# Eight experts after a small vision tower: outputs of one expert and the first layer of the next in turns

### What is the reference?

```python
xn2 = _layernorm(x, norm2_w, norm2_b).reshape(-1, C)        # 784 x 192
top_vals, top_idx = jax.lax.top_k(xn2 @ w_gate, 2)
gates = jax.nn.softmax(top_vals, axis=-1)
gates_full = zeros((T, 8)).at[arange(T)[:, None], top_idx].add(gates)
def body(acc, p):                                           # all 8 experts, all tokens
    w1, bb1, w2, bb2, g = p                                 # 192 x 768, 768, 768 x 192, 192, 784
    h = jax.nn.gelu(xn2 @ w1 + bb1, approximate=False)
    return (acc + g[:, None] * (h @ w2 + bb2), None)
```

### Which lines change?

Activations get two sets of buffers (the second in memory that attention has left). TensorE takes turns: one or two chunks of the next expert, then one group of outputs of this one. The three products of 192 rows are laid into 5 blocks of 128 rows (4.5 are needed, the half left over holds low x low). The outputs are three matmuls of 192 columns into one sum, over four banks, and one gated add. The weights of layer one and two have loads and splits of their own. Gate transposes and `b2` stand behind the first expert's first layer.

```diff
-        w1_s = [sb(f"w1s_{i}", [EK, 2, 2, HID], F16) for i in range(2)]
+        w1_s = [sb(f"w1s_{i}", [128, 5, HID], F16) for i in range(2)]
+        CHUNKS = [range(2 * g, 2 * g + 2) for g in range(5)] + [range(10, 11), range(11, 12)]
...
             def hidden(i, s, chunks):
...
-                    terms = [(wp, xp, c) for c in range(2) for wp, xp in ((0, x_h), (0, x_l), (1, x_h))]
-                    for m, (wp, xp, c) in enumerate(terms):
-                        mm = pe.matmul(PS[n % 4][:, 0:HT], w1_s[s][:, wp, c, 128 * hc:128 * hc + 128],
-                                       xp[:, c, h * HT:h * HT + HT], start=(m == 0), stop=(m == 5))
+                    for m, xp in enumerate((x_a, x_b, x_c, x_a, x_b)):
+                        mm = pe.matmul(PS[n % 4][:, 0:HT], w1_s[s][:, m, 128 * hc:128 * hc + 128],
+                                       xp[:, h * HT:h * HT + HT], start=(m == 0), stop=(m == 4))
                     mm.then_inc(e_h, 1)
...
+            def outputs(i, s, g):
+                if g == 0:
+                    pe.wait_ge(m_w2, i * 4 + (s * 2 + 2))
+                    pe.wait_ge(e_low, i * (4 * HC) + (s * 2 * HC + 2 * HC + 4))
+                pe.wait_ge(e_yc, i * (2 * NG) + (s * NG + g + 2))
+                o, gt = PS[4 + g % 4][0:GT, 0:E], slice(g * GT, g * GT + GT)
+                for hc in range(HC):
+                    pe.matmul(o, hid_h[s][:, hc, gt], w2_s[s][:, hc, 0, :], start=(hc == 0), stop=False)
+                    pe.matmul(o, hid_h[s][:, hc, gt], w2_s[s][:, hc, 1, :], start=False, stop=False)
+                    mm = pe.matmul(o, hid_l[s][:, hc, gt], w2_s[s][:, hc, 0, :], start=False, stop=(hc == HC - 1))
+                mm.then_inc(e_y, 1)
+
+            def both(i, s):
                 for g in range(NG):
...
+                    hidden(i + s, 1 - s, CHUNKS[g])
+                    outputs(i, s, g)
+
+            hidden(0, 0, range(8))
+            pe.wait_ge(t_gate, 1)
...
+            hidden(0, 0, range(8, 2 * HC))
             pe.wait_ge(t_gtc, 1)
...
+            with pe.Fori(0, NE // 2 - 1) as i:
+                both(i, 0)
+                both(i, 1)
+            both(NE // 2 - 1, 0)
+            for g in range(NG):
+                outputs(NE // 2 - 1, 1, g)
...
+            def gated(i, s, g):
+                gate_e = gate_s[:, g, bass.ds(i * 2 + s, 1)]
+                dve.wait_ge(e_yc, i * (2 * NG) + (s * NG + 4))
+                dve.wait_ge(e_y, i * (2 * NG) + (s * NG + g + 1))
+                dve.scalar_tensor_tensor(h_tok[:, g, :], PS[4 + g % 4][0:GT, 0:E], gate_e, h_tok[:, g, :],
+                                         ALU.mult, ALU.add).then_inc(e_yc, 1)
+
+            def both(i, s, last=False):
+
                 for g in range(NG):
...
+                    for n in CHUNKS[g]:
+                        low(i + s, 1 - s, n)
+                        if n == CHUNKS[g][0]:
+                            if g:
+                                gated(i, s, g - 1)
+                    if g in (0, 1) and not last:
+                        split_w1(i + 1, s, g)
+                    if g in (3, 4):
+                        split_w2(i + s, 1 - s, g - 3)
+                gated(i, s, NG - 1)
...
+            for n in range(2 * HC):
+                low(0, 0, n)
             for g in range(NG):
                 dve.wait_ge(t_b2, g + 1)
...
+                dve.tensor_tensor(h_tok[:, g, :], h_tok[:, g, :], PS[6 + g % 2][0:GT, 0:E], ALU.add).then_inc(t_b2c, 1)
             dve.wait_ge(t_b2c, NG)
+            dve.sem_inc(e_yc, 4)
```

More of the change, by code:

```diff
@@ L938, in tower @@
         rows = sb("rows", [128, 8, E])
-        wg = sb("wg", [EK, 2, NE])
+        wg = sb("wg", [128, 2, NE])
         b1 = [sb(f"b1_{i}", [128, HC]) for i in range(2)]
@@ L949, in tower @@
         gate_T = sb("gate_T", [NE, NG * GT])
-        w1 = [sb(f"w1_{i}", [EK, 2, HID]) for i in range(2)]
+        w1 = [sb(f"w1_{i}", [128, 3, HID]) for i in range(2)]
         w2 = [sb(f"w2_{i}", [128, HC, E]) for i in range(2)]
-        w1_s = [sb(f"w1s_{i}", [EK, 2, 2, HID], F16) for i in range(2)]
+        w1_s = [sb(f"w1s_{i}", [128, 5, HID], F16) for i in range(2)]
         w2_s = [sb(f"w2s_{i}", [128, HC, 2, E], F16) for i in range(2)]
@@ L956, in tower, with hid @@
         gate_s = sb("gate_s", [GT, NG, NE])
-        hid_h, hid_l = (v2b[:, m * HC * TOK // 2:(m + 1) * HC * TOK // 2].bitcast(F16)
-                        .rearrange("p (c t) -> p c t", t=TOK) for m in range(2))
+        def hid(t):
+            return t[:, 0:HC * TOK // 2].bitcast(F16).rearrange("p (c t) -> p c t", t=TOK)
+        hid_h = [hid(v2b), hid(ctx_T[:, :, :].rearrange("p c t -> p (c t)"))]
+        hid_l = [hid(v2b[:, HC * TOK // 2:]), hid(qk_T[1])]
         v1f = v1[:, :, :, :].rearrange("p a b c -> p (a b c)")
         hid_f = [v1f[:, m * HT:(m + 1) * HT] for m in range(4)]
-        x_h, x_l = (qk_T[0][0:EK, m * TOK:(m + 1) * TOK].bitcast(F16).rearrange("p (k t) -> p k t", t=TOK)
-                    for m in range(2))
+        x_n = qk_T[1][:, 0:2 * TOK].rearrange("p (k t) -> p k t", t=TOK)
+        x_a, x_b, x_c = (qk_T[0][:, m * TOK // 2:(m + 1) * TOK // 2].bitcast(F16) for m in range(3))
         t_in = sem("t_in"); t_const = sem("t_const"); t_attn = [sem("t_attn0"), sem("t_attn1")]
@@ L973, in tower @@
         t_gt = sem("t_gt"); t_gtc = sem("t_gtc"); t_b2 = sem("t_b2"); t_b2c = sem("t_b2c")
-        e_w = [sem("e_w0"), sem("e_w1")]; m_w = sem("m_w"); m_x = sem("m_x")
-        e_h = sem("e_h"); e_hg = sem("e_hg"); e_hi = sem("e_hi"); e_low = sem("e_low"); e_ya = sem("e_ya"); e_y = sem("e_y"); e_yc = sem("e_yc")
+        in_w1 = [sem("in_w1_0"), sem("in_w1_1")]; in_w2 = [sem("in_w2_0"), sem("in_w2_1")]
+        m_w1 = sem("m_w1"); m_w2 = sem("m_w2"); m_x = sem("m_x")
+        e_h = sem("e_h"); e_hg = sem("e_hg"); e_hi = sem("e_hi"); e_low = sem("e_low"); e_y = sem("e_y"); e_yc = sem("e_yc")
         t_done = sem("t_done"); t_h1 = sem("t_h1"); s_out = sem("s_out")
@@ L994, in _, with load_w1, load_w2 @@
                         sp.dma_start(dst, src).then_inc(t_const, 16)
[L995 to L1001, removed]
+            def load_w1(i, s):
+                sp.dma_start(w1[s][:], a["w1"][bass.ds(i * 2 + s, 1)].rearrange("o p k h -> (o p) k h")).then_inc(in_w1[s], 16)
+                sp.dma_start(b1[s][:], a["b1"][bass.ds(i * 2 + s, 1)].rearrange("o p k -> (o p) k")).then_inc(in_w1[s], 16)
+            def load_w2(i, s):
+                sp.dma_start(w2[s][:], a["w2"][bass.ds(i * 2 + s, 1)].rearrange("o p k h -> (o p) k h")).then_inc(in_w2[s], 16)
+            for s in range(2):
+                load_w1(0, s)
+                load_w2(0, s)
             with sp.Fori(1, NE // 2) as i:
                 for s in range(2):
-                    sp.wait_ge(m_w, i * 10 + (s * 5 - 5))
-                    load_expert(i, s)
+                    sp.wait_ge(m_w1, i * 6 + (s * 3 - 3))
+                    load_w1(i, s)
+                    sp.wait_ge(m_w2, i * 4 + (s * 2 - 2))
+                    load_w2(i, s)
             sp.wait_ge(t_done, 1)
@@ L1019, in transpose_tokens @@
                     for c in range(2):
-                        mm = pe.transpose(PS[6 + g % 2][0:EK, c * GT:c * GT + GT], src[:, g, c * EK:c * EK + EK],
+                        e0, e1 = (c * EK, c * EK + EK) if n < 2 else (c * 128, min(E, c * 128 + 128))
+                        mm = pe.transpose(PS[6 + g % 2][0:e1 - e0, c * GT:c * GT + GT], src[:, g, e0:e1],
                                           ident[0:GT, 0:GT])
@@ L1120, in _ @@
                 for c in range(2):
-                    mm = pe.matmul(PS[0][0:GT, g * NE:g * NE + NE], x_T2[:, c, g * GT:g * GT + GT], wg[:, c, :],
+                    ne = min(128, E - 128 * c)
+                    mm = pe.matmul(PS[0][0:GT, g * NE:g * NE + NE], x_n[0:ne, c, g * GT:g * GT + GT], wg[0:ne, c, :],
                                    start=(c == 0), stop=(c == 1))
@@ L1125, in _ @@
             pe.wait_ge(t_lgd, 1)
-            pe.wait_ge(m_x, 2)
+            pe.wait_ge(m_x, 5)
             def hidden(i, s, chunks):
-                pe.wait_ge(m_w, i * 10 + (s * 5 + 5))
+                pe.wait_ge(m_w1, i * 6 + (s * 3 + 3))
                 for n in chunks:
@@ L1138, in hidden @@
                     mm.then_inc(e_h, 1)
-            def outputs(i, s):
-                pe.wait_ge(e_low, i * (4 * HC) + (s * 2 * HC + 2 * HC + 4))
-                for g in range(NG):
[L1143 to L1150, removed]
@@ L1153, in _ @@
[L1153 to L1165, removed]
@@ L1166, in _ @@
-            outputs(NE // 2 - 1, 1)
-            pe.wait_ge(e_hg, NE * 2 * HC + 4)
+            def outputs(i, s, g):
[9 more added lines that the diff above has]
+                mm.then_inc(e_y, 1)
@@ L1169, in _ @@
+            def both(i, s):
+                for g in range(NG):
+                    hidden(i + s, 1 - s, CHUNKS[g])
+                    outputs(i, s, g)
+            hidden(0, 0, range(8))
+            pe.wait_ge(t_gate, 1)
```

(125 more changed lines are left out.)

### What did one profiled run look like?

How to read it: one execution, slowest core, us unless ns; L and a number is a source line. 1 busy time by engine, 2 the same in 40 slices (tenths; PEclk the granted TensorE clock), 3 DMA queues, 4 the chain that set the end, 5 groups by cost and what they waited for, 6 DMA issues and landing times. The chain is left out here.

```text
span 1531.1 us, 51281 instructions
## 1 busy us (share of the span) xinstructions
PE 1369.3 (89%) x20779; PEld 855.1 (56%) x20779; DVE 872.5 (57%) x2978; ACT 858.1 (56%) x1489; POOL 607.6 (40%) x311
## 2 busy tenths in 40 slices
PE   2899989989999999989999999999874587799995
PEld 1677755545555555545554555555643366566674
DVE  6555836555555555545555565565217645676764
ACT  4444436667777777757676777777222123444532
POOL 3000025667676666756666676667320000000000
PEclk9999989999999999999999999999975697799997
DMA  4757343444444434444443444443150100112100
GB/s 110 220 146 183 105 108 87 104 110 111 112 114 110 115 101 115 111 101 105 111 110 101 114 110 115 111 109 86 43 154 3 29 4 2 32 32 62 31 0 16
DMA packets 63483, 139.53 MB, mean 91 GB/s; under 512 B 13532, under 2 KB 20723, under 8 KB 63237
## 3 DMA queue, kind: packets, MB, share of 16 engines
q1 hardware_dynamic: 62132, 133.13, 33.4%
q10 hardware_dynamic: 1136, 3.31, 0.7%
HBM read 75.44 MB, written 10.48 MB: 56 GB/s over the span
## 5 line engine op out<-in xcount | busy, mean ns | idle before, releaser
L421 PE MATMUL bank<-imgs,r_h 64*64 64x450 f16 (+2 forms) x7056 | 408.7, 374 | 14.6 <-issue 9.9
L583 ACT ACTIVATE g<-bank,gn 128x256 f32<-128x256 f32 x392 | 198.6, 566 | 226.5 <-DVE gn L808 226.5
L872 POOL TENSOR_TENSOR vv<-vv,expo 128x8 f32<-128x8 f32 x101 | 165.4, 1637 | 389.5 <-DVE vv L795 389.5
L421 PEld LDWEIGHTS bank<-imgs,r_h 64*64 64x64 f16 x7056 | 192.3, 107 | 186.2 <-issue 62.6
L593 ACT ACTIVATE g2r<-bank,gn 128x256 f32<-128x256 f32 x392 | 250.1, 813 | 21.9 <-DMA g2s<-g2r 21.5
L878 POOL TENSOR_TENSOR imgs<-g,imgs 128x1024 f16<-128x1024 f32 x98 | 209.4, 2136 | 83.5 <-DVE gn L808 83.5
L884 POOL TENSOR_TENSOR mid<-g2s,mid 128x1024 f16<-128x1024 f32 x98 | 209.9, 2142 | 7.6 <-ACT mid L608 6.0
L438 PE MATMUL bank<-big,mid 128*64 128x384 f16 x1536 | 199.7, 328 | 6.6 <-POOL mid L884 3.9
L768 DVE BATCH_NORM_STATS2 stat<-bank 128x6 f32<-128x256 f32 x392 | 139.6, 419 | 110.0 <-PE bank L421 110.0
L421 PE MATMUL bank<-imgs,r_l 64*64 64x480 f16 (+2 forms) x3528 | 201.0, 369 | 0.0
L442 PE MATMUL bank<-big,mid 128*64 128x192 f16 x1536 | 189.9, 247 | 0.0
(11 more groups left out here) (185 smaller groups left out, 1715.3 us busy)
## 6 DMA issues: line engine op xcount, KB each, us to landing
g2s<-g2r SPq DMA_DIRECT2D x392, 128.0 KB, 2.4
im<-x_dram SPq DMA_DIRECT2D x294, 134.7 KB
g<-in_proj SPq DMA_DIRECT2D x48, 256.0 KB, 4.2
w<-in_w SPq DMA_DIRECT2D x16, 576.0 KB, 5.1
z_dram<-g2s SPq DMA_DIRECT2D x96, 54.0 KB
mid<-z_dram SPq DMA_DIRECT2D x6, 864.0 KB, 10.8
x_dram<-big ACTq DMA_DIRECT2D x2, 1488.4 KB, 10.3
big<-in_x SPq DMA_DIRECT2D x3, 784.0 KB, 8.0
```

The lines of the kernel that those rows point to most:

```text
L421: mm = pe.matmul(o[:, :, lo:hi, xl:xh], w[CH * r:CH * r + CH, t, :], img(s, part)[CH * r:CH * r + CH, 2 * h:2 * h + 2, lo + dy - 1:hi + dy ...
L583: op = act.activation(g1[s][:, k, :], c1p[s][k // 2][:, (k % 2) * PIX:(k % 2) * PIX + PIX], ACT.Gelu, bias=gn[s][:, 1, 0, k:k + 1], scale= ...
L872: pool.tensor_tensor(vv[:, 2], vv[:, 1], expo[:, 0:2 * QN].rearrange("p (l n) -> p l n", l=2), ALU.pow)\
```

### How fast was the old version?

| what | us |
|---|---|
| profiled execution / its span | 1532.92 / 1531.1 |
| TensorE / VectorE / ScalarE / GpSimd busy in the span | 1369.3 / 872.5 / 858.1 / 607.6 |
| first expert matmul starts | 1318.08 |
| first output matmul of expert 0, of expert 2 | 1335.76, 1383.61 (two experts: 47.85) |
| one GELU chunk / one high half on ScalarE | 0.586 / 0.529 |
| one gated add on VectorE | 0.418 |

### What did the forecast say?

The prediction took TensorE to set the time in the expert loop: 23 us saved there, 8 given back at the start and 6 saved at the end make 21 us net, so 1514 us, range 1506 to 1524.

### What happened to the run time?

The kernel now needs 1.2% less time.

The changed kernel takes 1515.44 us (median, 1509.37 to 1521.49), the kernel before beside it 1535.22 us: a ratio of 0.9875, 95% interval 0.9844 to 0.9905. Timed again beside the experiments it gave 0.9858, 0.9828 to 0.9887. The profiled executions took 1509.37 us (span 1507.2) and 1532.92 us (span 1531.1).

What follows compares the result with a forecast made beforehand.

Steps and rivals of the forecast that it cites:

- The loop: Expert loop on TensorE: 60 first-layer matmuls 9.95 us, outputs still 10.3 us; 20.6 us per expert, 3.3 less, 23 saved.
- Three loads in a row stay hidden: Output matmuls on TensorE: with three of 192 columns the third load stays hidden and outputs still take 10.3 us.
- the strongest way to a slower kernel: Outputs: 112-column loads holding the array 0.13 us make 16.4 us, near 1563 us; chance of over 0.5% slower 0.02.
- VectorE has room: Expert loop: VectorE drops one 0.42 us add in two and needs about 15 us per expert.
- The start: Before the first output: outputs begin about 6 us later, and a clock drop may add 2; 8 us given back.
- a clock drop: At the start of the expert stage: TensorE's granted clock may fall, adding 2 us.
- The end: After the last outputs: gate transposes and bias adds go, the stretch shrinks to about 1 us, saving 6.
- Sum: Whole kernel: 23 - 8 + 6 = 21 us saved net, giving 1514 us.

### Why was the prediction right?

The main cause is that TensorE set the time in the expert loop before, with 1.3 us of recorded idle time per expert (1.7 if its matmuls are counted by the distances between starts, 11.95 and 10.3 us of 23.92, since a record outlasts its slot), and sets it after without any, while its own work per expert shrank by 1.99 us: twelve chunks of five matmuls of 128 rows instead of six of 96, at 0.166 us each. So an expert takes 20.35 us where it took 23.92. Per expert, from one first output matmul to the one two experts on, halved:

| us per expert | six blocks of first layer | five blocks |
|---|---|---|
| old order, one set of activations | 23.92 | 23.58 |
| turns, two sets, weights split a turn ahead | 22.33 | 20.35 |

With only the sixth block put back in the changed kernel, the traced time from the layer norm ahead of the experts to the end grew from 208.6 to 222.9 us, and the ratio to the kernel before from 0.9858 to 0.9944. With only the five blocks put into the kernel before, the ratio was 0.9995. So the block is worth 1.99 us per expert in the new order and 0.35 in the old, and the turns are worth 1.59 us with six blocks and 3.23 with five. Of the 1.64 us that the old order lets go, up to 0.40 can come from the layout, which makes one split of weights on VectorE that much longer; the new order has the same split, and TensorE shows no wait for it. How the 1.59 us divide between turns, buffers and the earlier split was not tried.

- **The loop, forecast 20.6 us per expert and 23 us in all: right.** It is 20.35 us, and first to last output matmul shrank by 23.95 us. The sum took 60 first-layer matmuls at 0.166 us and the outputs at their old 10.3 us, with 0.35 us left for waits; the trace has TensorE busy for 20.40 us of 20.40, and about 0.1 us is left over.
- **Three loads in a row stay hidden: right.** This was the strongest way to a slower kernel, and it did not come: matmuls of 192 columns start 0.08 us apart, each with a load of 112 columns recorded as 0.13 us, and with pairs of 384 and 192 columns in their place two experts took the same 40.69 us. The Trainium skill ("TensorE: Matmul & The Clock Gate", section "LDWEIGHTS (loading the stationary operand)") gives a load as its columns over 1.2 in nanoseconds, by which 112 columns would be 93 ns by estimate, longer than the 0.08 us slot. The trace has one load and one matmul in each such slot all the same, so the measurement decides: the load's time is not the limit here.
- **VectorE has room: right, and the one sum of 192 columns in place of two counts for nothing in the loop.** The forecast was about 15 us of VectorE work per expert; it is 13.74 us in 20.4. With the second add put back it was 16.52 us, and the loop stayed as long as before. Taking an add from an engine that has a fifth of its time free even with it brings no time.
- **The start, forecast 8 us given back: right in size, incomplete in its parts.** The first output came 6.4 us later on the clock of the trace (1342.18 against 1335.76) and 7.3 us later from the layer norm; then about 1.2 us more went in the first turn (21.56 us from the first output of expert 0 to that of expert 1 where the loop has 20.35), for the granted clock was 0.50 until 1344.5 us. The forecast named three things: nothing of expert 1 is computed meanwhile, the bias adds stand behind the last low half, and a clock drop, for whose 2 us it had no row. All three hang on the early place of the bias and the gate transposes: with both put back behind the last expert, two chunks of expert 1 ran ahead of the first output, the clock stayed at 1.00, and the first output came 7.8 us sooner after the first expert matmul. By estimate from starts at either clock, the half clock cost 2.7 us. The forecast did not see 1.57 us ahead of the first expert matmul, most of it from 28 gate matmuls that take 6.65 us in their new layout and took 5.40.
- **The end, forecast 6 us saved: right.** It went from 7.22 to 0.81 us.
- **What the net of start and end hid.** By the forecast, start and end together lose 2 us, a small matter beside the loop, and it did not ask what the early bias alone is worth. With the bias and the gate transposes put back behind the last expert, the end cost 5.6 us and the start with the first turn gave 9.0: 205.2 us in place of 208.6 from the layer norm to the end, in one trace. So the early bias is a loss of about 3 us within a change that gains 23. The reason is in the chain: early, the adds and bias matmuls stand in turn between the last low half and the next first-layer matmuls, TensorE idles for 2.15 us, and the clock falls; late, TensorE goes through the first expert's first layer and two chunks of the next without a stop and then waits 1.12 us.
- **Sum.** 21 us forecast; 23.0 in the traces from the layer norm on; 20 and 20 us between the medians of the two timings (1535.22 to 1515.44, 1533.56 to 1513.37). The 3 us between trace and medians are less than the spread of the work ahead of the experts (its end lies anywhere within 7.1 us in the eight traces). 1514 us was forecast and 1515.44 measured; 1536.04 less the forecast 21 is 1515, so the prediction's last step is 1 us off.

The granted clock of TensorE was 1.00 up to 1334.0 us and fell to 0.50 by 1334.5, within an idle time of TensorE from 1333.04 to 1335.19, and was 0.99 to 1.00 again from 1344.6 on. The Trainium skill ("TensorE: Matmul & The Clock Gate", section "What's actually happening") has two states of that clock, 1.2 GHz when idle and 2.4 GHz when busy. The trace agrees on the two levels, and its fall came in idle time.

### What carries over to other kernels?

Taking work from the bounding engine pays only as far as no wait stands directly behind it: the same dropped block was worth 0.35 us per expert in one order and 1.99 in the other, so look in the trace at which waits end just ahead of the engine's work before counting columns. Turns between two phases, with a second set of buffers and weights prepared a turn ahead, are together what made the columns count here. Moving a small step from the end to the start is not free where the next work has to stand behind it; weigh the two places one by one, and mark stages from a point behind the noisy part.

### What was not expected of the hardware?

- The 28 gate matmuls in float32, 112 columns loaded and 8 streamed each, take 5.40 us with 96 rows in both halves and 6.65 us with 128 and 64 rows in turn, at a granted clock of 0.50 in both traces. Why unequal rows take 1.25 us more stays open. Before, then after:

```profile
1312.37 5.40 PE L1121 MATMUL bank<-wg,x_T 96*112 96x8 f32 x28 [0.44 <-ACT x_T L1189]
1311.79 6.65 PE L1133 MATMUL bank<-wg,k_T 128*112 128x8 f32 x28 [0.49 <-ACT k_T L1200]
```

- The clock fell within one idle time of TensorE of 2.15 us and stayed at 0.50 for some 10 us, although TensorE's records show it at work from 1335.2 us on (first float32 bias matmuls, then the first layer). About 2.7 us of work were lost, by estimate. With the bias late, an idle time of 1.12 us stood ahead of the first output and the clock stayed at 1.00; what decides between the two was not tried.
